# Order of statistics, edge ranking, transposes and state products in the first two phases of a graph layer kernel

## The edit

In the start, statistics of tiles 2 and 3 and the normalization of tile 3 move forward, and tiles 4 and 5 leave it: their statistics join the loop of phase 0 (steps 0 and 1). Tile 1 is evacuated in step 0. TensorE transposes tile c+2 ahead of the products of step c instead of behind them, and in phase 0 its state products run two steps behind instead of one. `act_hi` and `act_lo` of tile c+2 come behind `v_hi` and `v_lo` of step c. The edge ranking of phase 1 is cut into pieces, each early (ahead of the sum of squares) or late (ahead of the wait for the root) in a step, and the scatters start a step later.

```diff
@@ GpSimd
-            ln0_pow(4)
-            ln0_pow(5)
             for c in range(T):
-                if 2 <= c < 6:
+                if c < 6:
                     ln0_pow(c + 4)
                 kv(c)
...
-                if g == T + 5:
+                if g == T + 6:
                     pool.wait_ge(S["edge_placed"], 2)
                     pool.wait_ge(S["minus_out"], 16)
-                if g >= T + 5:
-                    n = SCATTERS * (g - T - 5)
+                if g >= T + 6:
+                    n = SCATTERS * (g - T - 6)
@@ TensorE, a step
+                        if ph == 0 and c + 2 < T:
+                            ln0(c + 2)
                         pe.wait_ge(S["v_scaled"], g - 1)
                         if ph == 0:
                             pe.wait_ge(S["ln0_lo"], c + 1)
                         nodes_unit([2 * j, 2 * j + 1], tile_of(act_hi, c), tile_of(act_lo, c),
                                    [slot, slot + 1], DIAG[h]).then_inc(S["kv_ready"], 1)
-                        if ph == 0 and c + 2 < T:
-                            ln0(c + 2)
-                        if ph == 1 and c == 4:
+                        if ph == 1 and c == 2:
                             edge_totals()
-                    if not (isinstance(c, int) and c == 0):
+                    if ph == 0:
+
+                        if c > 1:
+                            states(c - 2, j, P, sbank)
+                        if c == T - 1:
+                            states(T - 2, 1 - j, P, sbank)
+                    elif not (isinstance(c, int) and c == 0):
                         states(g - 1, 1 - j, P, sbank)
@@ ScalarE, start and a step
+            ln0_xn(3)
             ln0_hi(2)
-            ln0_xn(3)
...
-            ln0_xn(4)
-            ln0_xn(5)
...
-                    if ph == 0 and 2 <= c < T - 2:
-                        ln0_hi(c + 2)
                     act.wait_ge(S["v_scaled"], g + 1)
...
                     act.activation(v_hi_t[:, j, :], v16[:, j, :], ACT.Copy).then_inc(S["v_hi"], 1)
+                    if ph == 0 and 2 <= c < T - 2:
+                        ln0_hi(c + 2)
                     act.wait_ge(S["k_normed"], g + 1)
                     act.activation(k_hi_t[:, j, :], kb[:, j, :], ACT.Copy, scale=SX).then_inc(S["k_hi"], 1)
-                    if ph == 0 and 2 <= c < 6:
+                    if ph == 0 and c < 6:
                         ln0_xn(c + 4)
@@ VectorE, start
+            ln0_stats(2)
             first_lo(1)
-            ln0_stats(2)
             ln0_nmr(2)
+            ln0_stats(3)
             first_lo(2)
+            ln0_nmr(3)
             ln0_lo(2)
-            ln0_stats(3)
-            ln0_nmr(3)
             first_lo(3)
             ln0_lo(3)
-            ln0_stats(4)
-            ln0_nmr(4)
-            ln0_stats(5)
-            ln0_nmr(5)
@@ VectorE, the pieces of the ranking (their instructions are the old ones)
+            def edge_work(c, early):
+
+                if c == 0 and early:
+                    edge_blocks()
+                if c == 0 and not early:
+                    edge_members()
+                if c == 1 and early:
+                    edge_ranks(range(0, T // 2))
+                if c == 1 and not early:
+                    edge_ranks(range(T // 2, T))
+                    edge_counts()
+                if c == 2 and not early:
+                    edge_iotas()
+                if c == 3 and early:
+                    edge_offsets()
+                if c == 3 and not early:
+                    edge_positions()
+                if c == 4 and early:
+                    edge_places()
+                if c == 5 and early:
+                    edge_rows()
+                if c == 5 and not early:
+                    edge_spare_rows()
@@ VectorE, a step (evacuate holds the two evacuations that kv had)
+                def kv(c, j, conv, ph=ph):
+                    g = T * ph + c
+                    if ph == 0 and c == 0:
+                        dve.wait_ge(S["prep_step"], 1)
+                        evacuate(0, 0)
+                        evacuate(1, 1)
+                    elif not (ph == 0 and c == 1):
+                        evacuate(c, j)
...
-                    if ph == 0 and 2 <= c < 6:
+                    if ph == 0 and c < 6:
                         ln0_stats(c + 4)
+                    if ph == 1:
+                        edge_work(c, True)
...
-                    if ph == 0 and 2 <= c < 6:
+                    if ph == 0 and c < 6:
                         ln0_nmr(c + 4)
-                    if ph == 0 and 2 <= c < T - 2:
-                        ln0_lo(c + 2)
                     dve.wait_ge(S["v_hi"], g + 1)
                     dve.tensor_tensor(v_lo_t[:, j, :], v16[:, j, :], v_hi_t[:, j, :], ALU.subtract)\
                         .then_inc(S["v_lo"], 1)
+                    if ph == 0 and 2 <= c < T - 2:
+                        ln0_lo(c + 2)
+                    if ph == 1:
+                        edge_work(c, False)
...
-                    if ph == 1 and c == 0:
-                        edge_blocks()
-                    if ph == 1 and c == 1:
-                        edge_ranks()
-                    if ph == 1 and c == 4:
-                        edge_positions()
-                    if ph == 1 and c == 5:
-                        edge_rows()
```

More of the change, by code:

```diff
@@ L52 @@
 SCATTERS = 7
-assert SCATTERS * (3 * T - 5) >= EJ
+assert SCATTERS * (3 * T - 6) >= EJ
 SW = 256.0
@@ L1499, in edge_blocks, with edge_members @@
                 dve.memset(tmp, 1.0)
+            def edge_members():
                 for b in range(T):
@@ L1502, in edge_blocks, with edge_ranks, edge_counts, edge_iotas @@
                 then(m)
-            def edge_ranks():
-                for b in range(T):
+            def edge_ranks(blocks):
+                for b in blocks:
                     m = dve.tensor_tensor_scan(cum[:, b, :], tmp, member[:, b, :], 0.0, ALU.mult, ALU.add)
                 then(m)
+            def edge_counts():
                 dve.tensor_copy(e_small[:, 0, 0:T], cum[:, :, EJ - 1]).then_inc(S["edge_tot"], 1)
-            def edge_positions():
+            def edge_iotas():
                 dve.wait_ge(S["const_made"], 10)
@@ L1515, in edge_positions, with edge_offsets @@
                 dve.tensor_copy(giota[:], giota_i[:])
+            def edge_offsets():
                 dve.wait_ge(S["edge_tot"], 2)
@@ L1525, in edge_positions @@
                 then(dve.scalar_tensor_tensor(offs, before, -1.0, offs, ALU.add, ALU.add))
+            def edge_positions():
                 for b in range(T):
@@ L1529, in edge_positions, with edge_places @@
                 then(m)
+            def edge_places():
                 then(dve.tensor_reduce(rowf, posb[:].rearrange("p b j -> p j b"), AX.X, ALU.add))
@@ L1542, in edge_rows, with edge_spare_rows @@
                 then(dve.tensor_scalar(part, pi, TG - 1, None, ALU.bitwise_and))
+            def edge_spare_rows():
+                part = es_i[:, 1, :]
                 then(dve.tensor_copy(tmp, part))
@@ L1588, in _, with evacuate @@
                 kk, h = ph // 2, ph % 2
-                def kv(c, j, conv, ph=ph, kk=kk, h=h):
+                def evacuate(c, j, ph=ph, kk=kk, h=h):
                     g = T * ph + c
-                    if ph == 0 and c == 0:
-                        dve.wait_ge(S["prep_step"], 1)
                     dve.wait_ge(S["kv_ready"], g + 1)
```

## The computation

```python
xn = layernorm(x)                                  # x: 1250 x 1024
x = x + gnn(xn, src, dst) + mix(xn)                # two SAGE layers, 20000 edges; linear attention
x = x + moe(layernorm(x))                          # 8 experts, top 2

# mix, of which the k and v part is concerned:
ks = xn + xn @ Wk[k].T + bk[k]                     # k = 0, 1
vs = xn + xn @ Wv[k].T + bv[k]
ks = silu(ks) + 0.5
ks = ks / (norm(ks, over a head of 64) + 1e-6)
state = prod over k of (ks.T @ vs per head)
```

## The kernel as it stood

| what | us |
| --- | --- |
| median of 3 runs | 2004.46 |
| the profiled execution: time / span | 2003.13 / 2001.6 |
| TensorE busy | 1809.9 (90%) |
| VectorE / ScalarE / GpSimd busy | 1089.8 / 619.5 / 487.9 |
| from one tile's evacuation to the next in phase 1 (192.41 to 203.44) | 11.03 |
| twelve state products of a tile (247.25 to 248.48) | 1.23 |

### Its profile

The page is one execution under the profiler, slowest core; times in us unless marked ns, Lnnn a source line. Parts: engine busy times, 40 slices in busy tenths (PEclk is TensorE's granted clock), DMA queues, the critical chain, the costliest instruction groups (busy, mean ns, idle before and its releaser), DMA issues. The chain is left out here.

```text
span 2001.6 us, 30036 instructions
## 1 busy us (share of the span) xinstructions
PE 1809.9 (90%) x10458; PEld 989.3 (49%) x10458; DVE 1089.8 (54%) x1754; ACT 619.5 (31%) x802; POOL 487.9 (24%) x515
## 2 busy tenths in 40 slices
PE   6999899999999999999999999999948999999900
PEld 2454444444555444444555544444426667766600
DVE  5665654555676338888402322243365776767455
ACT  4432222323355103333211111001104655655311
POOL 2112378876222300000000000022121111111066
PEclk9999999999999999999999999999978999999955
DMA  6110021111010430001023111123247888888654
GB/s 243 39 58 27 24 73 43 43 33 53 27 42 21 159 135 1 21 28 34 15 92 119 64 47 48 53 85 115 84 165 272 311 303 295 302 308 304 238 166 148
DMA packets 68674, 232.17 MB, mean 116 GB/s; under 512 B 12449, under 2 KB 12705, under 8 KB 68609
## 3 DMA queue, kind: packets, MB, share of 16 engines
q1 hardware_dynamic: 39600, 141.80, 19.8%
q0 software_dynamic: 29008, 89.48, 12.9%
HBM read 186.96 MB, written 44.29 MB: 116 GB/s over the span
## 5 line engine op out<-in xcount | busy, mean ns | idle before, releaser
L731 PE MATMUL ps<-wslot,act_hi 128*128 128x512 f16 x1280 | 488.4, 382 | 6.1 <-issue 2.4
L732 PE MATMUL ps<-wslot,act_hi 128*128 128x512 f16 x1280 | 487.9, 381 | 0.0
L733 PE MATMUL ps<-wslot,act_lo 128*128 128x512 f16 x1280 | 487.9, 381 | 0.0
L733 PEld LDWEIGHTS ps<-wslot,act_lo 128*128 (+1 forms) x1280 | 125.8, 98 | 153.2 <-issue 3.6
L731 PEld LDWEIGHTS ps<-wslot,act_hi 128*128 (+1 forms) x1280 | 125.9, 98 | 152.5 <-issue 8.0
L732 PEld LDWEIGHTS ps<-wslot,act_hi 128*128 (+1 forms) x1280 | 125.9, 98 | 140.9 <-issue 3.2
L1947 DVE SCALAR_TENSOR_TENSOR wslot<-stage,wslot 128x1024 f16<-128x1024 f32 x128 | 152.9, 1223 | 53.5 <-ACT wslot L1366 52.7
L510 POOL DMA_INDIRECT bucket_rows<-pay,idx x160 | 160.2, 1001 | 54.2 <-issue 45.8
L1104 PE MATMUL ps<-xT_hi,wslot 128*128 128x256 f16 x544 | 149.0, 274 | 0.0
L1105 PE MATMUL ps<-xT_lo,wslot 128*128 128x256 f16 x544 | 149.0, 274 | 0.0
L1106 PE MATMUL ps<-xT_hi,wslot 128*128 128x256 f16 x544 | 148.9, 274 | 0.0
(11 more groups left out here) (299 smaller groups left out, 2875.3 us busy)
## 6 DMA issues: line engine op xcount, KB each, us to landing
stage<-in_weights SPq DMA_DIRECT2D x208, 512.0 KB, 4.9
moe_rows<-yo POOLq DMA_DIRECT2D x34, 512.0 KB
b_bc<-in_b SPq DMA_DIRECT2D x17, 512.0 KB, 6.1
xin<-in_x SPq DMA_DIRECT2D x10, 512.0 KB, 5.4
xin<-in_x POOLq DMA_DIRECT2D x10, 512.0 KB, 6.0
mixed<-mo POOLq DMA_DIRECT2D x10, 512.0 KB, 3.3
xm<-mixed POOLq DMA_DIRECT2D x10, 512.0 KB, 4.4
y<-yb POOLq DMA_DIRECT2D x10, 512.0 KB, 4.1
```

Of the source, the lines that this page charges most:

```text
L731: pe.matmul(ps[:, b, :], lh, w_at(s, pos, 0, 0, 512), start=(pos == 0), stop=False)
L732: pe.matmul(ps[:, b, :], lh, w_at(s, pos, 1, 0, 512), start=False, stop=False)
L733: m = pe.matmul(ps[:, b, :], ll, w_at(s, pos, 0, 0, 512), start=False, stop=(pos == KC - 1))
```

## On the chip

Run time went up by 0.99%.

| what | before | after |
| --- | --- | --- |
| median, us | 2004.58 (4 runs, 2003.27 to 2006.9) | 2024.68 (4 runs, 2024.08 to 2025.16) |
| ratio | | 1.0099, 95% interval 1.0081 to 1.0116 |
| span of the profiled execution, us | 2001.6 | 2023.2 |
| TensorE busy, us | 1809.9 | 1817.7 |

The account below looks back on a forecast made before the run. TensorE was taken to set the end where the change acts, so its waits removed and made count. Sum: 2004.5 - 12 - 1 + 2 + 22 + 8 = 2023 us, range 2009 to 2033.

Parts of the forecast that it names:

- The waits in the loop: Head of steps 3 to 7, phase 0: TensorE's transposes wait about 4.5 us each for banks act_lo must leave, 22 us.
- The clock behind the waits: Behind each wait at the head of steps 3 to 7: clock loss of some 1.6 us, 8 us in all.
- Phase 1: Edge ranking cut into pieces, scatters a step later: k_lo waits of 3.40 and 5.15 us and slow clock go, 12 us off.
- The start: Before the loop of phase 0: reordering may give 1 us, while a longer wait for xn adds 2 us.
- The wait ahead of step 2: Early phase 0: the 7.0 us wait for k_lo becomes one of about 9 us for xn, adding 2 us.
- The rival: Loop of phase 0: act_lo made during the products, or bank wait met earlier; 1993 us, chance 0.06 for faster.

## Afterwards

### Why the prediction was right, and where its terms were off

The main cause of the slower time is the place of the transposes. They write banks 6 and 7, which hold the tile before until `act_lo` has been taken from them. VectorE takes it in the step of the products before, and starts that step only when those products have ended. Ahead of the next products the transposes therefore wait 4.3 to 5.3 us at the head of each of five steps, 24.9 us in all; in the kernel before, behind the products, they waited for nothing in these steps. Undoing this one move in the changed kernel gave 1982.0 us in place of 2024.7, and making it alone in the kernel before gave 2037.1 in place of 2002.5. The page "Perfetto Trace Analysis" of the Trainium skill, in its section on performance opportunities, says that a gap repeating on the engine that should be saturated can mean too little SBUF or PSUM for the next tile. The trace agrees in that five waits of one kind were each ended by the read that frees the two banks. But with the same two banks and the transposes behind the products only one wait of 4.57 us was left, so the order alone makes or removes them here; more banks were not tried.

Point by point, by the stretches of the two traces:

- The waits in the loop. Forecast 22 us, measured 24.9. The argument was that `act_lo` ends 5.7 us behind the products and 1.3 us of state products stand in between. The waits came to 5.0 us in the mean where 4.5 was forecast. The twelve state products filled 0.84 us (63.02 to 63.86) and not 1.3: the 1.23 us that stood behind the estimate were read behind a gap, at a granted clock near 0.5. The rest is how much VectorE does ahead of `act_lo` in a step: with 0.49 us for the next weights the wait was 5.3 us (twice), without it 5.0 (twice), and in the last step, which has no statistics of a later tile, 4.3. With only the transposes moved, and `v_lo` left behind `act_lo`, the five waits were 22.0 us.
- The clock behind the waits. Forecast 8 us, measured 11.9 (the loop's 36.8 us less 24.9, of which about 11 is the clock). This is the term that was mis-sized most. Its 1.6 us for a wait came from phase 1, where twelve short state products and then products follow the wait. Here eight transposes come first, also at the lower level (granted clock 0.50, which is 1.2 GHz): they show 1.94 us in place of 1.04, about 0.9 us more for each wait. The products behind them lost 1.4 us for each wait in the mean, near the 1.6 forecast, though unevenly: behind the first wait nine products followed each other at 0.43 us and not 0.22 (1.9 us more), behind the second only three.
- Phase 1. Forecast 12 us off, measured 13.5 between tile 4 of phase 1 and tile 0 of phase 2. The waits of 3.40 and 5.15 us and about 3.5 us of lower clock behind them went as forecast; a wait of 0.80 us for weights at the start of phase 2, which the forecast left out, went too. With only the ranking cut into pieces and the scatters a step later the kernel took 1991.8 us in place of 2002.5, and its trace is 13.1 us shorter over the two phases: the gain does not come from the later phase 0. The reason given holds for the first wait alone. The 5.15 us came from GpSimd, which started seven scatters (233.94 to 242.85 us) ahead of the root that VectorE waited 7.61 us for; how much of the gain the pieces gave and how much the later scatters is not shown.
- The start. Forecast 1 us lost in the sum (2 lost, 1 won), measured 2.4 us won up to tile 2. The wait in front of step 2 grew from 7.01 to 8.07 us, 1 us where 2 was forecast. What was too small was the 1 us for the reordered start: the waits of 1.08 us for `xn` and 2.25 us for the weights' low parts went, with them a stretch at the lower clock, and the first products ended at 41.09 us in place of 45.51. The 2.4 us is that of one pair of traces. The start as it was before ended these products at 44.1 to 48.1 us in three traces, the new start at 38.1 to 41.1 in three, so it is faster by 3 us or more, but the size is not settled.
- The wait ahead of step 2. The forecast took it for a changed wait of the start, 9 us for `xn` in place of 7. It was 8.07 us, and it too comes from the place of the transposes: with them back behind the products no wait stood there.
- The sum. 18.5 us more was forecast and 20.1 measured. The loop was worse than forecast by 7 us, the start and phase 1 better by 5. The mechanism of the loss was right, but that the sum came within 2 us of the measured time is in part luck: its errors cancelled.
- The rival, that `act_lo` would be made during the products and 1993 us would come out, fell with the first of the five waits in the trace.

State products two steps behind are no part of the loss: with them one step behind the changed kernel took 2025.1 us, with the same five waits.

### What to carry to other kernels

Before work that fills a buffer is moved ahead of a long block, look at who empties the buffer, and at what starts the emptying: here it was the end of the block before, so the move turned a hidden chain of 6 us into five waits of 5 us. Count a gap of TensorE with the slow clock of all that follows it, the transposes included: 2.4 us a gap in the mean here (1.6 to 3.0) beside 5.0 us of waiting. When an engine waits, look past the engine named to what stood in front in its order: one wait of phase 1 was put down to the ranking and came from the scatters. And measure the parts of a bundled change apart: this one held a gain of 13 us and a better start, which together gave 1982.0 us as soon as one move was left out.

### What the runs showed of the hardware

Transposes as well as products run at either clock: eight fp32 transposes of 128x128 show 1.94 us behind a gap (granted clock 0.50) and 1.04 us in a full stream (1.00). The page "TensorE: Matmul & The Clock Gate" of the Trainium skill, in its section on the PE-mode transpose, says that the full clock doesn't engage for transposes, and that they don't count as busy in the same way. For these transposes in the midst of products the measurement differs on the first point: they ran at 1.00. On the second, TensorE runs nothing but sixteen transposes in the first 15 us. In the run with only the transposes of the loop moved, and in the changed kernel:

```profile
12.46 1.57 PE L741 MATMUL ps<-ident,xn 128*128 128x128 f32 x8 [0.57 <-ACT xn L1153]
15.89 0.38 PE L731 MATMUL ps<-wslot,act_hi 128*128 128x512 f16 x1 [1.86 <-DVE act_lo L1455]
16.11 0.38 PE L732 MATMUL ps<-wslot,act_hi 128*128 128x512 f16 x1
```
```profile
12.84 1.97 PE L739 MATMUL ps<-ident,xn 128*128 128x128 f32 x8 [1.11 <-ACT xn L1157]
16.27 0.58 PE L729 MATMUL ps<-wslot,act_hi 128*128 128x512 f16 x1 [1.46 <-DVE act_lo L1457]
16.65 0.63 PE L730 MATMUL ps<-wslot,act_hi 128*128 128x512 f16 x1
```

In the first, the second eight transposes were already faster and the products stood 0.22 us apart from the start, the distance of the full clock, though the engine had run only transposes; in the second the first products stood about 0.4 us apart. So transposes alone can precede the full clock here, but do not in every execution. This is read from the distances, as the clock column shows 1.00 in this stretch of both.

With the transposes of the changed kernel back behind the products, TensorE was busy without a gap from 16 to 60 us, at a granted clock of 1.00, and the next limit showed at once: VectorE waited 6.0 us for the weights of the next phase in step 2, and TensorE 4.57 us behind it. The estimate made for this kernel before it ran, 1978 us, had left that wait out; it took 1982.0.
